# Forming the two weighted copies of x on VectorE out of PSUM, not on GpSimd out of an SBUF copy

### What is the reference?

```python
x = x + mamba_block(layernorm(x))        # the stage of the change, below
x = x + quantised_ffn(layernorm(x))      # blocks of 32, fp6 grid, 128x128 weight
x = x + long_convolution(layernorm(x))   # FFT, filter made by a small MLP
x = x + quantised_ffn(layernorm(x))

# inside the mamba block, per token t, 4 heads of 64 channels, 64 states:
xBC = silu(conv4(x @ W_in))              # xs, B, C
dt  = softplus(dt + dt_bias);  dA = exp(dt * A)
h   = dA_t * h + (dt_t * xs_t) outer B_t
y   = h @ C_t + D_param * xs
```

### Which lines change?

ACT's copy `take_xn`, the tile XN and its semaphore go. The function `inputs` moves from GpSimd's program to VectorE's, reads bank 0 itself, and stands after `gate(c)` in every odd slot, and for pair 0 after `decays(0)`. The projection that overwrites bank 0 now waits for both products instead of the copy.

```diff
-            def inputs(j):                                   # GpSimd
-                u = j % 2
-                pool.wait_ge(xn_ready, j + 1)
...
-                pool.tensor_tensor(flat(WX[:, u]), flat(XN[:, u]), wide(DWT, j), ALU.mult).then_inc(wx_ready, 1)
-                pool.tensor_tensor(flat(XDT[:, u]), flat(XN[:, u]), wide(DT, j), ALU.mult).then_inc(wx_ready, 1)
...
             decayed_c(0)
-            inputs(0)
...
-                if c % 2 == 1 and c + 1 < C:
-                    inputs((c + 1) // 2)
...
+            def inputs(j):                                   # VectorE
+                u = j % 2
...
+                dve.wait_ge(xt_psum, j + 1)
+                if 2 * j in (c0 for c0, c1 in GROUPS):
+                    dve.wait_ge(dwt_ready, 1 if j == 0 else 2)
+                if j >= 2:
+                    dve.wait_ge(intra_psum, 2 * j - 2)
+                    dve.wait_ge(state_psum, 2 * j - 2)
+                x_of = XT_B[:, :].rearrange("p (g d) -> p g d", d=HD)
+                dve.tensor_tensor(flat(WX[:, u]), x_of, each(DWT), ALU.mult).then_inc(wx_ready, 1)
+                dve.tensor_tensor(flat(XDT[:, u]), x_of, each(DT), ALU.mult).then_inc(wx_ready, 1)
...
             decays(0)
+            inputs(0)
             weigh(0)
...
                 if c < C:
                     gate(c)
+                if c % 2 == 1 and c + 1 < C:
+                    inputs((c + 1) // 2)
...
-            def take_xn(j):                                  # ACT
-                act.wait_ge(xt_psum, j + 1)
-                if j >= 2:
-                    act.wait_ge(wx_ready, 2 * (j - 1))
-                act.activation(XN[:, j % 2].rearrange("p e h d -> p (e h d)"), XT_B[:, :], ACT.Copy)\
-                    .then_inc(xn_ready, 1)
...
                 if j >= 1:                                   # TensorE, project(j)
                     pe.wait_ge(raw_ready, j)
-                    pe.wait_ge(xn_ready, max(j - 1, 1))
+                    pe.wait_ge(wx_ready, 2 * max(j - 1, 1))
...
                 if i == 0:                                   # TensorE, block_dft(i)
-                    pe.wait_ge(xn_ready, PAIRS)
+                    pe.wait_ge(wx_ready, 2 * PAIRS)
```

More of the change, by code:

```diff
@@ L82, in build @@
         CT = sb("CT", [P, 4, P])
-        XN = sb("XN", [P, 2, 2, NH, HD])
         XDT = sb("XDT", [P, 2, 2, NH, HD])
@@ L213, in build @@
             sem(n) for n in ("weights_ready", "wq_ready", "wqt_psum", "wdt_ready"))
-        x_psum, bc_psum, z_psum, raw_ready, wbc_ready, z_silu, conv_ready, x_silu, bc_silu, xt_psum, xn_ready = (
+        x_psum, bc_psum, z_psum, raw_ready, wbc_ready, z_silu, conv_ready, x_silu, bc_silu, xt_psum = (
             sem(n) for n in ("x_psum", "bc_psum", "z_psum", "raw_ready", "wbc_ready", "z_silu", "conv_ready", "x_silu",
-                             "bc_silu", "xt_psum", "xn_ready"))
+                             "bc_silu", "xt_psum"))
         wx_ready, g_psum, bnt_psum, bn_ready, es_ready, mt_ready = (
@@ L463, in _ @@
             pool.memset(HS[:, :, :], 0.0).then_inc(ones_ready, 1)
-            wide = lambda a, j: a[:, 2 * j:2 * j + 2, :].rearrange("p e h -> p (e h)").unsqueeze(2)\
-                .broadcast_to((P, 2 * NH, HD))
-            flat = lambda a: a.rearrange("p e h d -> p (e h) d")
-            def inputs(j):
-                u = j % 2
-                pool.wait_ge(xn_ready, j + 1)
-                if 2 * j in (c0 for c0, c1 in GROUPS):
-                    pool.wait_ge(dwt_ready, 1 if j == 0 else 2)
-                if j >= 2:
-                    pool.wait_ge(intra_psum, 2 * j - 2)
-                    pool.wait_ge(state_psum, 2 * j - 2)
-                pool.tensor_tensor(flat(WX[:, u]), flat(XN[:, u]), wide(DWT, j), ALU.mult).then_inc(wx_ready, 1)
-                pool.tensor_tensor(flat(XDT[:, u]), flat(XN[:, u]), wide(DT, j), ALU.mult).then_inc(wx_ready, 1)
             def decayed_c(c):
@@ L762, in _ @@
             heads = lambda a: a.rearrange("p (h d) -> p h d", d=HD)
+            def inputs(j):
+                u = j % 2
+                each = lambda a: a[:, 2 * j:2 * j + 2, :].rearrange("p e h -> p (e h)").unsqueeze(2)\
+                    .broadcast_to((P, 2 * NH, HD))
+                flat = lambda a: a.rearrange("p e h d -> p (e h) d")
+                dve.wait_ge(xt_psum, j + 1)
[7 more added lines that the diff above has]
+                dve.tensor_tensor(flat(XDT[:, u]), x_of, each(DT), ALU.mult).then_inc(wx_ready, 1)
             def decays(c):
@@ L1110, in silu_bc @@
                                bias=CBC[:, 0:1]).then_inc(bc_silu, 1)
-            def take_xn(j):
-                act.wait_ge(xt_psum, j + 1)
-                if j >= 2:
-                    act.wait_ge(wx_ready, 2 * (j - 1))
-                act.activation(XN[:, j % 2].rearrange("p e h d -> p (e h d)"), XT_B[:, :], ACT.Copy)\
-                    .then_inc(xn_ready, 1)
             def take_bn(c):
@@ L1248, in _ @@
             take_ut(2)
-            take_xn(0)
             silu_z(0)
@@ L1259, in _ @@
                     raw(2)
-                if c % 2 == 0 and j + 1 < PAIRS:
-                    take_xn(j + 1)
                 if c == 1:
```

### What does the profiler show before the change?

One profiled execution on the slowest core, in us unless ns is written; L12 is line 12 of the kernel. 1 busy time (PEld: TensorE's weight loads), 2 busy tenths in 40 slices (PEclk: granted clock), 3 DMA queues, 4 the chain that ended last, 5 costly groups with the idle time before them and its releaser, 6 DMA issues.

```text
span 335.4 us, 4148 instructions; the slowest of 8 cores (330.6 to 335.4 us)
## 1 busy us (share of the span) xinstructions
PE 213.3 (64%) x1141; PEld 176.2 (53%) x1141; DVE 264.3 (79%) x770; ACT 117.2 (35%) x291; POOL 152.8 (46%) x193
## 2 busy tenths in 40 slices
PE   0147848987984993599964196983996764304033
PEld 0036627756883972388843075972796554203032
DVE  5185294744899679779999999789968999996986
ACT  1045434577370242452420252151633425003010
POOL 5122374213175449171199434129313933944921
PEclk9999795697997898599589578589587796557555
DMA  3791640026020110101100000000000000000001
GB/s 79 181 191 42 130 122 2 1 59 183 31 53 14 47 36 13 43 5 48 48 0 2 0 0 3 0 0 0 4 0 1 1 2 0 0 1 0 0 0 31
DMA packets 10133, 11.51 MB, mean 34 GB/s; under 512 B 3456, under 2 KB 5696, under 8 KB 10048
## 3 DMA queue, kind: packets, MB, share of 16 engines
q1 hardware_dynamic: 10112, 11.27, 13.8%
HBM read 10.93 MB, written 0.33 MB: 34 GB/s over the span
## 4 chain that ended last, share of the span: by engine, by line
DVE 42%; PE 29%; issue 7%; POOL 3%; ACT 3%; DVEq 0%; ACTq 0%; POOLq 0%
DVE XC L718 6%; PE bank L1488 4%; PE bank L1478 3%; PE bank L1507 3%; PE bank L1517 2%; DVE GB L811 2%; DVE st_t L628 2%; PE bank L1387 2%; PE bank L1332 2%; PE bank L1349 1%; PE bank L1414 1%; DVE YT L799 1%; DVE QWV L651 1%; DVE reg L831 1%; DVE ST L859 1%
## 5 line engine op out<-in xcount | busy, mean ns | idle before, releaser
L488 POOL TENSOR_TENSOR CTE<-ECR,CT 64x512 f32<-64x512 f32 x16 | 22.8, 1423 | 70.8 <-PE bank L1464 40.3
L718 DVE SCALAR_TENSOR_TENSOR XC<-XR,CW,XC 128x256 f32<-128x256 f32 x48 | 36.9, 834 | 2.3 <-ACT XC L1085 2.3
L769 DVE TENSOR_TENSOR_SCAN ES<-DAR,MK 128x512 f32<-128x512 f32 x16 | 25.8, 1610 | 8.1 <-DMA DAR<-decay_rows 8.1
L1556 PE MATMUL bank<-reg,G 128*128 128x128 f32 x64 | 12.2, 368 | 22.7 <-ACT reg L1185 22.7
L1556 PEld LDWEIGHTS bank<-reg,G 128*128 128x128 f32 x64 | 11.5, 277 | 23.4 <-ACT reg L1185 21.9
L1507 PE MATMUL bank<-reg,W 128*128 128x256 f32 x64 | 23.3, 535 | 0.0
L1462 PE MATMUL bank<-MT,XDT 128*64 128x128 f32 x128 | 22.5, 316 | 0.0
L1499 PE MATMUL bank<-MK,reg 128*128 128x128 f32 x16 | 4.7, 411 | 26.3 <-ACT reg L1145 26.1
L1507 PEld LDWEIGHTS bank<-reg,W 128*128 128x128 f32 x64 | 16.7, 273 | 5.1 <-ACT reg L1154 1.2
L526 POOL TENSOR_TENSOR QV<-QV,QM 128x256 f32<-128x256 f32 x5 | 4.2, 840 | 33.0 <-DVE QV L654 33.0
L1464 PE MATMUL bank<-CTE,HS 128*64 128x128 f32 x128 | 19.1, 309 | 0.0
(11 more groups left out here) (223 smaller groups left out, 678.9 us busy)
## 6 DMA issues: line engine op xcount, KB each, us to landing
DAR<-decay_rows SPq DMA_DIRECT2D x16, 256.0 KB, 3.7
ECR<-decay_rows SPq DMA_DIRECT2D x16, 128.0 KB, 4.2
X<-in_tokens_dram SPq DMA_DIRECT2D x4, 256.0 KB, 9.1
reg<-in_pos_dram SPq DMA_DIRECT2D x1, 512.0 KB, 8.8
G<-in_dft_dram SPq DMA_DIRECT2D x1, 512.0 KB, 8.8
W<-in_L_attn_a_mlp_w_dram SPq DMA_DIRECT2D x2, 256.0 KB, 6.9
GI<-in_idft_dram SPq DMA_DIRECT2D x1, 512.0 KB, 7.7
WI<-in_L_attn_a_W_in_dram SPq DMA_DIRECT2D x1, 322.0 KB, 5.1
```

The costliest lines, as they stand in the source:

```text
L488: pool.tensor_tensor(heads(CTE[0:NS, c % 2, :]), heads(ECR[:, c % 4, :]), CT[0:NS, c % 4].unsqueeze(1).broadcast_to((NS, NH, P)), ALU.mult)\
L718: ins = dve.scalar_tensor_tensor(out=dst, in0=XR[:, u, m, k:k + PT], scalar=CW[:, m, k:k + 1], in1=dst, op0=ALU.mult, op1=ALU.add)
L769: dve.tensor_tensor_scan(ES[:, :, :].rearrange("p h t -> p (h t)"), DAR[:, c % 4, :], IDENT4, 0.0, ALU.mult, ALU.add).then_inc(es_ready, 1)
L1556: mm = pe.matmul(DFT_B[n % 3][:, r * P:(r + 1) * P], G[:, s, r, :], N3[:, s, :], start=True, stop=True)
```

### How long did it take before?

| | |
|---|---|
| time, median of 3 runs | 338.18 us (335.57 to 338.19) |
| profiled execution, slowest core's span | 335.4 us (all cores 330.6 to 335.4) |
| VectorE (DVE) busy | 264.3 us, 79%, 770 instructions |
| TensorE (PE) busy | 213.3 us, 64% |
| GpSimd (POOL) busy | 152.8 us, 46%, 193 instructions |
| ACT busy | 117.2 us, 35% |
| chain that ended last | DVE 42%, PE 29%, issue 7%, POOL 3%, ACT 3% |

### What was expected?

VectorE was taken to set the pace from 100 to about 290 us. 10.3 us given back, against 5.4 us for added products and 1 us at the start, net about -4 us: 334.5 us, between 330 and 340 us.

### Faster or slower?

The edit cost 3.1% of the run time.

| | before | after |
|---|---|---|
| time, median of 4 runs | 337.98 us | 347.0 us (346.8 to 348.41) |
| ratio to before, 95% interval | | 1.0307 [1.0265, 1.0349] |
| profiled span, slowest core | 335.4 us | 346.3 us (all cores 339.9 to 346.3) |
| VectorE busy | 264.3 us | 260.3 us |
| TensorE busy | 213.3 us | 210.2 us |

A forecast was written before the change was run, and what follows sets the result against it.

The forecast's parts named there:

- The cost of GpSimd's products: On VectorE, five of eight pairs are stretched by 2.06 us of GpSimd products each; moving them gives back 10.3 us.
- The duration of the new products: Sixteen added VectorE products out of PSUM, like MT at 0.674 us: about 1.35 us a pair, 10.8 us in all.
- their price: Four of the added pairs of products fall on a saturated VectorE, costing 5.4 us; the others fall into its waits.
- The release of the bank: At the start, project(1) waits until about 40.8 us, formerly released at 36.7 us; TensorE then has slack, charged 1 us.
- The way to a slower kernel that the prediction named: VectorE instructions stay stretched, some 4 us come back, 10.8 us plus 1 us are paid: 346 us; chance of slower 0.19.

### Why was the prediction wrong?

The main cause of the 3% is the release of PSUM bank 0. The projection of the next pair overwrites this bank and has to wait for its last reader. That was ACT's copy, soon after the transposes; in the changed kernel the last reader is the second VectorE product, which stands in VectorE's program after `gate`, behind a whole convolution and the norm steps. TensorE, in its own program order, waits there for 27.1 us (1.3 us before), one wait of 12.0 us, and ACT waits behind it. With nothing changed in the original kernel but that the projection also waits for a 0.06 us memset at that place of VectorE's program, the kernel took 352.75 us, a ratio of 1.0481. With the VectorE products kept and only the release put back to the copy, it took 328.62 us, 0.9764. Both factors together, each ratio times 336.1 us, the original's median beside these runs (the ratios' intervals are 1.4 to 1.6 us to either side):

| | released by ACT's copy | released at VectorE's late place |
|---|---|---|
| products on GpSimd | 336.1 us (before) | 352.3 us |
| products on VectorE | 328.2 us | 346.4 us (the change) |

The late release costs 16 to 18 us in either row; moving the products gives 6 to 8 us in either column. The change does both: +10.3 us. The table's lower left reads the products from SBUF and its lower right from PSUM. That isn't the cause of the difference: with the products read from PSUM as in the changed kernel and only placed half a pair earlier on VectorE, the kernel took 326.0 us, a ratio of 0.9687, or 325.6 us in the terms of the table, 20.8 us less than the changed one.

Point by point:

- **The cost of GpSimd's products, right.** The prediction gave back 5 x 2.06 = 10.3 us, for five pairs whose products lay inside a hold of VectorE. With these products left out the kernel was 11.8 us faster (9.3 to 14.4), and VectorE's busy time fell by 11.5 us with the same program. The count is borne out by the trace of the kernel before: in each of the last five pairs one VectorE instruction with all its operands in SBUF, of 4.27 to 6.60 us, spans both products, and in the first three none does.
- **The duration of the new products, right; their price, probably too high.** They took 0.677 us where 0.674 was read from MT, a product that also reads PSUM. Charged were 5.4 us for four pairs on a full VectorE. Against the kernel without any of these products, the one with them half a pair earlier took 1.3 us more and the one with them on VectorE out of ACT's copy 3.9 us more, each known to some 3 us. In the changed kernel VectorE's busy time fell by 4.0 us, although 10.8 us were added: its other work shrank by 14.8 us, 3.3 us more than leaving out the products had taken off it; why is open.
- **The release of the bank, wrong: this is the step that failed.** The prediction said of it: "TensorE has slack after that, and I charge 1 us". It looked only at the start, where the second pair's projection moved from 36.7 to 41.6 us, near the 40.8 us that it had computed. That did cost little: VectorE's output of the first chunk came 1.4 us later (53.55 against 52.11 us), that of the third at the same time (74.40 against 74.42 us), and the kernel at 326.0 us still has 5.5 us of that wait. But the diff changes the same wait for every pair. Four later projections waited for 3.3, 1.9, 12.0 and 3.6 us, and this term was absent from the sum. Its size was 18 us, from the kernel whose products read ACT's copy (328.2 us) to the changed one (346.4 us).
- **The way to a slower kernel that the prediction named: its time was right and its reason wrong.** It gave 346 us, from a VectorE that pays 10.8 us and gets 4 us back. The measured time is 347.0 us, yet VectorE's busy time fell, and with no product added to VectorE the wait alone made the kernel slower than that. That the two times agree is chance.
- **Slack on an engine doesn't absorb a wait in the middle of its program.** TensorE was busy 64% of the span before. In the 12.0 us wait it had no matmul at all, and what it held up was the path: ACT's copy of the projected x, the scaling of the hidden rows behind it, and VectorE, which then waited 9.5 us for the chunk's matmuls. The matmuls of the hidden rows started at 148.03 us where they had started at 137.77 us. Not all of a wait is lost, as TensorE had also idled 9.42 us there before; from chunk 7 to chunk 8 the changed kernel took 7.2 us more (14.0 against 6.8 us). A short wait can go with as much: around the last one, of 3.6 us, the way from chunk 9 to chunk 10 was 8.2 us longer (23.5 against 15.3 us), with the projection 12.7 us later than before and ahead of long runs of matmuls of the later layer. How the 18 us divide among the five waits wasn't measured.

Why the wait can't just be dropped: the projection overwrites what the products still read. The Trainium skill, in "PSUM — Partial Sum Buffer", section "PSUM bank collisions raise a hardware error", asks for semaphores by bank and quadrant, not by address. The trace shows the wait doing so: the projection starts at 143.81 us, 0.14 us after XDT's end at 142.99 + 0.68 us. Dropping it wasn't tried.

### What carries over to other kernels?

When a product moves to the engine that reads the PSUM bank, that engine's program order becomes the bank's release, and every instruction ahead of it in that order is added to the time for which the bank is held. Follow each semaphore whose producer a diff changes, for every iteration and not just for the first: when is it wanted, and what stands in the new producer's program ahead of it? An early copy (0.6 us on ACT here) can be worth its engine time for the release alone; or the same products can stand at the earliest place where their input is there, which made this change 3.1% faster instead of 3.1% slower.

### What did the runs show of the hardware?

A VectorE instruction with all operands in SBUF can be held past the ends of several GpSimd instructions and not just of one: in the kernel before, a 128x4 step took 5.59 us beside GpSimd work, and with GpSimd's products out VectorE's busy time fell by 11.5 us. Products with an operand in PSUM weren't touched: all sixteen took 0.668 to 0.680 us in the changed kernel. Of the same products out of an SBUF copy, three took 1.70 to 1.76 us and thirteen the same 0.67 to 0.68 us, so without GpSimd beside them PSUM gains nothing. The Trainium skill, in "SBUF — State Buffer", section "SBUF: two separate sides", says that the port pair shared by VectorE and GpSimd is an exclusive lock, taken for a whole instruction by a VectorE operation that is in a 2-port mode or has two SBUF inputs, or by a GpSimd one, and that the other blocks. The traces agree for the products and for MT, which have one SBUF input and were never held, and for the forms with two, which were; but the 5.59 us outlasts the GpSimd instructions that run beside it, CTE with 1.27 us and WX with 1.03 us among them, so here a hold lasts longer than one instruction, and the measurement decides.

That step began at 198.64 us. GpSimd's timeline beside it, in the kernel before:

```profile
198.50 1.27 POOL L488 TENSOR_TENSOR CTE<-ECR,CT 64x512 f32<-64x512 f32 x1 [9.96 <-PE bank L1464]
199.73 1.03 POOL L478 TENSOR_TENSOR WX<-XN,DWT 128x512 f32<-128x512 f32 x1
200.73 1.03 POOL L479 TENSOR_TENSOR XDT<-XN,DT 128x512 f32<-128x512 f32 x1
201.73 1.26 POOL L500 TENSOR_TENSOR VF<-VF 128x512 f32<-128x512 f32 x1
202.95 1.26 POOL L501 TENSOR_TENSOR VF<-VF 128x512 f32<-128x512 f32 x1
```

It ends at 204.23 us, together with the fifth product, and passed over four ends of GpSimd instructions before.

Not every hold lasts to the end of GpSimd's run. With the products on VectorE out of ACT's copy, the first one began 0.2 us behind a GpSimd instruction, and ended 0.56 us after that instruction did, while GpSimd's next one was under way and took 1.71 us, where its fastest in this kernel is 1.26 us:

```profile
39.52 1.35 POOL L473 TENSOR_TENSOR CTE<-ECR,CT 64x512 f32<-64x512 f32 x1 [12.21 <-DMA ECR<-decay_rows]
39.73 1.70 DVE L759 TENSOR_TENSOR WX<-XN,DWT 128x512 f32<-128x512 f32 x1
...
40.83 1.71 POOL L525 TENSOR_TENSOR X<-X,B 128x512 f32<-128x512 f32 x1
```

This hold is as the quoted section has it: it lasted until the GpSimd instruction under way had ended. What decides between a short and a long hold is open.

After the long wait the projection runs at the lower clock. The same four matmuls took 2.04 us after it and 1.13 us in the kernel before. The stretches, of the kernel after over the wait and over the matmuls (length, busy time (instructions) of PE, PEld, DVE, ACT and POOL, granted clock, DMA share, GB/s):

```profile
131.80:143.80 12.00, 0.00 (x0) 0.02 (x1) 11.51 (x27) 0.95 (x3) 5.00 (x4) 0.63 0.08 19
```
```profile
143.80:145.90 2.10, 2.04 (x4) 1.15 (x4) 0.79 (x2) 0.01 (x1) 0.00 (x0) 0.50 0.40 132
```

And of the kernel before over the same matmuls, and over the start of the hidden rows' matmuls behind its own idle stretch of 9.4 us:

```profile
127.20:128.40 1.20, 1.15 (x5) 0.68 (x4) 1.20 (x2) 0.22 (x1) 1.20 (x3) 1.00 0.00 0
```
```profile
137.70:139.00 1.30, 1.23 (x5) 0.65 (x5) 1.30 (x4) 0.98 (x4) 0.00 (x0) 0.50 0.00 0
```

The granted clock was 0.50, the 1.2 GHz level, behind 12 us without a matmul, and 1.00, the 2.4 GHz level, where the matmuls followed on others. The kernel before lost the clock in the same part of the program too: the first four matmuls of the hidden rows took 1.27 us in both. So the late release didn't bring the low clock there; it put the projection, which had run ahead of the idle stretch, behind it, for 0.9 us more. Over the wait VectorE worked for 11.5 of the 12.0 us: its program order put that work ahead of the products.
